# Second attention: scores of four blocks as quads of 32-row products, output products by quarters

### What is the reference?

```python
def _L1_xattn_ref(hidden_states, encoder_hidden_states, wq, wk, wv, wo, ln_w):
    ...
    q = q.transpose(0, 2, 1, 3)
    k = jnp.repeat(k, N_REP, axis=1)      # 8 key heads, each for 4 query heads
    v = jnp.repeat(v, N_REP, axis=1)
    scores = jnp.einsum('bhqd,bhkd->bhqk', q, k) / np.sqrt(HEAD_DIM).astype(np.float32)
    attn = jax.nn.softmax(scores.astype(jnp.float32), axis=-1).astype(q.dtype)
    out = jnp.einsum('bhqk,bhkd->bhqd', attn, v)
    out = out.transpose(0, 2, 1, 3).reshape(B, Qlen, HIDDEN)
    return jnp.einsum('bqh,dh->bqd', out, wo)
```

### What was edited?

Blocks 8 to 11 are laid out anew. Instead of two pairs (each one query part, 64-row products), a quad multiplies one query part's four 32-row quarters with the keys, one quarter into each of the four banks; two quads fill the left and the right halves of the four banks. A block is then a pair of key heads for two query parts, and its output products go half to output 0 and half to output 1, so that both outputs are complete with the fourth block. The signal that scores are there is given by the second quad alone. The copies of outputs 0 and 1 wait for that fourth block; the copy of output 1 now stands ahead of block 15's exps. In TensorE's stream the later score pairs and the first output-weight product change places.

```diff
@@ -60,6 +60,9 @@
 
 
 S_LEAD = 4
+
+
+QUARTERS = P // SLOT
 
 
 def flamingo_block(nc, t):
@@ -205,8 +208,6 @@
                     queries, keys = q0[:, at], k0[:, :, at]
                 else:
                     pe.wait_ge(S["q1"], b // 2 + 1)
-                    if b == 0:
-                        pe.wait_ge(S["k1b"], 1)
                     queries, keys = q1[:, b // 2, :], k1b[:, :, :]
                 for two in range(2):
                     heads = slice(2 * two, 2 * two + 2)
@@ -217,6 +218,20 @@
                                   start=True, stop=True)
                         if two == 1:
                             last.then_inc(S["scores"], 1)
+
+            def score_quad(rep):
+
+                pe.wait_ge(S["q1"], rep + 1)
+                if rep == 0:
+                    pe.wait_ge(S["probs"], BANKS)
+                    pe.wait_ge(S["k1b"], 1)
+                for quarter in range(QUARTERS):
+                    rows = slice(quarter * SLOT, (quarter + 1) * SLOT)
+                    heads = slice(quarter % 2 * 2, quarter % 2 * 2 + 2)
+                    last = mm(SC[quarter][:, rep * HALF:(rep + 1) * HALF].rearrange("p (h j) -> p h j", h=2),
+                              q1[rows, rep, :], k1b[rows, heads], start=True, stop=True)
+                    if rep == 1:
+                        last.then_inc(S["scores"], 1)
 
             def transposes(n):
                 if n < BANKS:
@@ -268,17 +283,28 @@
                     if b % 2 == 0 and pair >= 2:
                         pe.wait_ge(S["on0"], pair - 1)
                 else:
-                    if n == BANKS:
-                        pe.wait_ge(S["gelu"], 2)
                     out = O1[pair % 2][:, 0:P]
-                    if b % 2 == 0 and pair >= 2:
+                    if b % 2 == 0:
                         pe.wait_ge(S["o1"], pair - 1)
-                    if b == 0 or b == 2:
-                        pe.wait_ge(S["q1"], 3 + pair)
                 for h in range(BH):
                     v = v0[:, b // GROUPS, b % GROUPS, h, :] if n < BANKS else v1[:, b % 2 * BH + h, :]
                     last = mm(out[h * SLOT:(h + 1) * SLOT, :], v, probt[:, n % 2, h * P:(h + 1) * P],
                               start=b % 2 == 0, stop=b % 2 == 1)
+                last.then_inc(S["pv"], 1)
+
+            def quarter_values(n):
+
+                quarter = n - BANKS
+                pe.wait_ge(S["probt"], n + 1)
+                if quarter == 0:
+                    pe.wait_ge(S["gelu"], 2)
+                    pe.wait_ge(S["q1"], REP)
+                for rep in range(2):
+                    for two in range(2):
+                        h = quarter % 2 * 2 + two
+                        at = slice((2 * rep + two) * P, (2 * rep + two + 1) * P)
+                        last = mm(O1[rep][h * SLOT:(h + 1) * SLOT, 0:P], v1[:, quarter // 2 * BH + h, :],
+                                  probt[:, n % 2, at], start=quarter < 2, stop=quarter >= 2)
                 last.then_inc(S["pv"], 1)
 
             def out0_flip(w):
@@ -447,23 +473,29 @@
                     last.then_inc(S["xht_mm"], 1)
             q1_mm(0)
             q1_mm(1)
-            score_pair(BANKS)
+            score_quad(0)
+            score_quad(1)
             q1_mm(2)
-            score_pair(BANKS + 2)
             q1_mm(3)
-            for n in range(BANKS, 2 * BANKS):
-                if n % 2 == 0 and n + S_LEAD < 2 * BANKS:
-                    score_pair(n + S_LEAD)
-                if n == 2 * BANKS - 1:
-                    last_transposes(n)
-                else:
-                    transposes(n)
-                if n > BANKS:
-                    values(n - 1)
-                if n == 2 * BANKS - 3:
-                    wo_mm(0)
-                if n == 2 * BANKS - 2:
-                    wo_mm(1)
+            transposes(BANKS)
+            score_pair(BANKS + QUARTERS)
+            transposes(BANKS + 1)
+            quarter_values(BANKS)
+            score_pair(BANKS + QUARTERS + 2)
+            transposes(BANKS + 2)
+            quarter_values(BANKS + 1)
+            transposes(BANKS + 3)
+            quarter_values(BANKS + 2)
+            transposes(BANKS + 4)
+            quarter_values(BANKS + 3)
+            wo_mm(0)
+            transposes(BANKS + 5)
+            values(BANKS + 4)
+            transposes(BANKS + 6)
+            values(BANKS + 5)
+            wo_mm(1)
+            last_transposes(2 * BANKS - 1)
+            values(BANKS + 6)
             values(2 * BANKS - 1)
             wo_mm(2)
             wo_mm(REP - 1)
@@ -508,7 +540,7 @@
                 last.then_inc(S["probs"], 1)
 
             def o1_copy(rep):
-                act.wait_ge(S["pv"], BANKS + 2 * rep + 2)
+                act.wait_ge(S["pv"], BANKS + max(2 * rep + 2, QUARTERS))
                 act.activation(o1[:, rep, :], O1[rep % 2][:, 0:P], ACT.Copy).then_inc(S["o1"], 1)
 
             def out0_copy(w):
@@ -617,7 +649,9 @@
                 probs(n)
                 if n == 2 * BANKS - 3:
                     o1_copy(0)
-            for rep in range(1, REP):
+                if n == 2 * BANKS - 2:
+                    o1_copy(1)
+            for rep in range(2, REP):
                 o1_copy(rep)
             for h in range(2):
                 act.wait_ge(S["xlt_mm"], h + 1)
```

### Where does the old version spend its time?

One profiled execution on the slowest core, in us unless ns is written; L12 is line 12 of the kernel. 1 busy time (PEld: TensorE's weight loads), 2 busy tenths in 40 slices (PEclk: granted clock), 3 DMA queues, 4 the chain that ended last, 5 costly groups with the idle time before them and its releaser, 6 DMA issues.

```text
span 68.5 us, 1315 instructions; the slowest of 8 cores (67.9 to 68.5 us)
## 1 busy us (share of the span) xinstructions
PE 58.6 (85%) x431; PEld 36.1 (53%) x431; DVE 46.6 (68%) x122; ACT 39.5 (58%) x146; POOL 27.2 (40%) x42
## 2 busy tenths in 40 slices
PE   4994997799979797998998999997999998988530
PEld 1332665555636365934565878764655453354300
DVE  0057889967998986996699528468998944192350
ACT  0710329999996969692894104999999311041100
POOL 6403003898999996300000700079678500003000
PEclk9999999999999999999999999999999999999999
DMA  0968899999971000000000000000000000000003
GB/s 0 269 73 179 209 353 410 416 347 257 319 287 54 0 5 0 0 0 0 10 0 0 0 0 0 0 0 0 0 0 10 0 0 0 0 0 0 0 20 133
DMA packets 2183, 5.74 MB, mean 84 GB/s; under 512 B 383, under 2 KB 832, under 8 KB 1922
## 3 DMA queue, kind: packets, MB, share of 16 engines
q1 hardware_dynamic: 1886, 5.52, 26.5%
q10 hardware_dynamic: 292, 0.15, 0.7%
HBM read 5.41 MB, written 0.26 MB: 83 GB/s over the span
## 4 chain that ended last, share of the span: by engine, by line
PE 52%; DVE 23%; ACT 7%; issue 5%; DMA 5%; POOL 3%; DVEq 1%
PE SC L216 10%; PE PT L235 6%; PE SC L348 6%; DMA x<-in_x 5%; DVE probt L713 4%; DVE nmax L702 4%; PE O L280 3%; PE O L332 3%; ACT prob L502 3%; PE SC L322 3%; PE A L280 2%; DVE bn L637 2%; POOL rs L905 2%; PE PT L482 2%; PE SC L405 2%
## 5 line engine op out<-in xcount | busy, mean ns | idle before, releaser
L504 ACT ACTIVATE prob<-SC,nmax 128x128 f32<-128x128 f32 x32 | 11.4, 461 | 2.8 <-DVE nmax L702 2.8
L702 DVE TENSOR_REDUCE nmax<-SC 128x4 f32<-128x512 f32 x16 | 10.7, 683 | 3.2 <-PE SC L216 3.1
L905 POOL TENSOR_TENSOR rs<-ve,halfm 128x1 f32<-128x1 f32 x4 | 2.3, 580 | 20.4 <-DVE ve L641 18.9
L502 ACT ACTIVATE prob<-SC,nmax 128x128 f32<-128x128 f32 x32 | 9.2, 469 | 2.0 <-DVE nmax L702 2.0
L910 POOL TENSOR_TENSOR prob<-prob,prec 128x512 f32<-128x512 f32 x7 | 7.2, 1041 | 7.1 <-DVE prec L707 7.1
L235 PE MATMUL PT<-w,prob 128*128 128x128 f32 x56 | 9.1, 286 | 0.9 <-POOL prob L910 0.4
L713 DVE COPY probt<-PT 128x512 f32<-128x512 f32 x14 | 9.5, 679 | 0.4 <-PE PT L235 0.3
L504 ACT ACTIVATION_READ_ACCUMULATOR prob<-SC,nmax 128x1 f32 x32 | 9.3, 301 | 0.0
L235 PEld LDWEIGHTS PT<-w,prob 128*128 128x128 f32 x56 | 5.9, 140 | 4.9 <-ACT prob L502 1.7
L192 PE MATMUL SC<-warm_src 128*128 128x512 bf16 x19 | 6.0, 465 | 0.9 <-POOL warm_src L947 0.9
L216 PE MATMUL SC<-k,q 64*128 64x256 f32 x32 | 4.3, 399 | 0.5 <-ACT prob L502 0.5
(11 more groups left out here) (176 smaller groups left out, 113.2 us busy)
## 6 DMA issues: line engine op xcount, KB each, us to landing
wf<-in_wf SPq DMA_DIRECT2D x2, 512.0 KB, 9.0
wq<-in_wq SPq DMA_DIRECT2D x1, 1024.0 KB, 10.7
wo<-in_wo SPq DMA_DIRECT2D x1, 1024.0 KB, 12.3
wkv<-in_wkv SPq DMA_DIRECT2D x1, 512.0 KB, 10.4
wlow<-in_wlow SPq DMA_DIRECT2D x1, 272.0 KB, 12.3
x<-in_x SPq DMA_DIRECT2D x1, 256.0 KB, 3.4
ctxn<-in_ctxn SPq DMA_DIRECT2D x1, 256.0 KB, 8.9
ctxt<-in_ctxt SPq DMA_DIRECT2D x1, 256.0 KB, 10.6
```

What stands on the lines that cost most here:

```text
L502: last = act.activation(out, src, ACT.Exp, bias=nmax[:, n, h:h + 1])
L504: last = act.activation(out, src, ACT.Exp, bias=nmax[:, n, h:h + 1], accum_out=psum_[:, n - BANKS, h:h + 1])
L702: dve.tensor_reduce(nmax[:, n, :], SC[n % S_BANKS][:, :].rearrange("p (h j) -> p h j", h=BH), AX_X, ALU.max, negate=True).then_inc(S["nmax ...
```

### How fast was the old version?

| | before |
|---|---|
| time, median of 3 runs | 70.67 us (70.6 to 70.82) |
| the profiled execution | 70.7 us; span 68.5 us on the slowest core (67.9 to 68.5) |
| PE busy | 58.6 us (85%) |
| VectorE (DVE) busy | 46.6 us (68%) |
| ScalarE (ACT) busy | 39.5 us (58%) |
| GpSimd (POOL) busy | 27.2 us (40%) |
| chain that ended last | PE 52%; DVE 23%; ACT 7% |
| exps of the second attention (L504) | 32 in 11.4 us, after 2.8 us idle |
| their scores (L216) | 32 instructions, 4.5 us |

### What was predicted before the run?

The prediction took a relay with never-resting ScalarE as the bound: a 1.9 us stall plus 0.2 for the second copy, partly absorbed, put the last transposes 1.1 us late; 70.67 + 1.0 = 71.7 us, range 71.1 to 72.5.

### Did it help?

Run time went up by 3.0%.

| | before | after |
|---|---|---|
| time, median | 70.69 us (70.6 to 70.82, 4 runs) | 72.89 us (72.83 to 72.9, 4 runs) |
| ratio, with 95% interval | | 1.0305 (1.0286 to 1.0324) |
| span of the slowest core in the profile | 68.5 us | 70.7 us |
| VectorE busy | 46.6 us (68%) | 46.2 us (65%) |
| ScalarE busy | 39.5 us (58%) | 39.6 us (56%) |

What follows compares the result with a forecast made beforehand.

Steps and rivals of the forecast that it cites:

- The main cause: ScalarE before the copy of output 0: stands from about 50.4 to 52.3, 1.9 us, waiting for the fourth output product.
- The quads: TensorE's first scores: both quads take about one pair's 1.13 us; roughly 1.1 us of work goes where exps don't wait.
- The step that failed: Fourth block's output product on TensorE: stays at 52.07, behind a VectorE copy of 51.33 to 52.01 that can hardly come earlier.
- The tail: End of the second attention: last normalisation ends near 56.7 instead of 54.85, last transposes near 57.3, 1.1 us late.
- 1.4 us of slack: Before the last transposes: TensorE reached them at 56.22, 1.4 us after they were ready, so part of the delay is absorbed.
- The second way: TensorE's tail: block 14's transposes wait for normalisation (about 55.3), then 0.6 transposes, 0.4 values, 1.0 second output-weight product.
- the 1.06 of the prediction: TensorE's tail: the first output-weight product, 1.06 us at 53.41, leaves the stretch before the last transposes.
- The prediction's own last step: After the last transposes: the rest follows as before, so 70.67 + 1.0 = 71.7 us.

### Why the prediction missed

**The main cause.** ScalarE copies output 0 ahead of the exps of block 14, and with the change that copy waits for the fourth block's output products. ScalarE, which had run its exps without a gap, stands 2.77 us. In the kernel before, the same late wait alone (with idle products that keep TensorE's clock) gave 72.78 us against 70.66, and the whole change gives 72.89 against 70.69. The near equality is partly luck: in the whole change the copy came about 0.9 us later still, and the first output-weight product, moved ahead, gave 0.7 us back behind it. With both copies moved behind the last exps, the changed kernel took 71.91 us. The prediction named this cause.

**The quads: right.** It said that both quads together take about one old pair's 1.13 us, and that the 1.1 us of TensorE's work saved lie where the exps do not wait for it. They took 1.17 us, the first exp moved from 42.13 to 42.23, and TensorE stood 1.21 us before block 8's transposes. The Trainium skill, "TensorEngine Tiling (Array Packing)", section "Key Properties", says that different tiles can load weights and multiply in parallel; the trace agrees, with sixteen 32-row instructions in 1.17 us beside eight 64-row ones in 1.13.

**The step that failed: when the fourth block's output products come.** The prediction put them where block 11's products had stood before, at 52.07, and the copy at 52.3, for a stall of 1.9 us; it said that VectorE's copy of that block "can hardly come earlier" and priced nothing that makes it later. The copy of output 0 started at 53.47, 1.17 us later than forecast, and ScalarE stood 2.77 us (counted from 50.70, where its last record ends; from 50.4, as the forecast counts, 3.1 us). The 1.17 us are, from the rows, about: the old products ended at 52.5 and not at 52.3 (0.2, a term that the prediction read too small); VectorE's copy of block 11 started at 51.94 instead of 51.33 (0.61) and ended at 52.62; TensorE was ready only at 52.79 (0.17); and the products then took to about 53.4, 0.2 longer than before. With both parts below undone and the copies behind the exps, block 11's products started at 52.02, the old place, so these two parts are all that made them start late. Two parts of the change stand behind the last three:

- *Slower output products.* A block's four output products had taken 0.36 us, four column groups side by side. The quarter layout sends two to each of two banks in the same two groups, and they take 0.57 us. Four blocks pay that ahead of the copy, 0.21 us each. With output 1's products moved to the other two groups the time fell from 72.89 to 72.39 us and the stall from 2.77 to 2.20. The Trainium skill, "TensorE: Matmul & The Clock Gate", section "Why this matters for your kernels", advises to put each small product's output at its own 32 partitions so that each lands in a distinct column group; the trace agrees, with 0.36 us beside 0.57.
- *The turn of the scores.* The change issues the third scores pair behind block 8's transposes. It moved from 45.09 to 45.71, the fourth pair from 48.19 to 48.84, and the row maximum of block 14, which stands ahead of block 11's copy on VectorE, from 49.35 to 50.01. With the third pair put first again the time fell to 72.32 us and the stall to 2.22. The prediction wrote nothing of this part of the change.

The diff showed both parts. The old output products (0.43 us a block in the trace before, with four groups side by side) warned of the first, and block 8's transposes (0.66 us there) ahead of the pair bounded the second.

**The tail: the sum held, its slack did not.** The prediction let 1.4 us of slack ahead of the last transposes absorb part of the delay. It then went another way: block 14's transposes wait for their late normalisation, and 0.6, 0.4 and 1.0 us follow to the last transposes. The second way is what ran: 56.53, 57.11, 57.47, 58.43. TensorE's wait of 0.64 us stood one step earlier, before block 12's output products at 56.00. Their copy was held on VectorE behind the reciprocals of block 14, a link that the prediction does not have; GpSimd's normalisation of block 14 ended at 56.47, so both links gave nearly the same date. The slack absorbed nothing: with the late copy alone, block 12's products and the last transposes both came 2.02 us later. What lowered the end was the first output-weight product, which left the stretch from block 12's products to the last transposes: 2.43 us instead of 3.17, so 0.74 us and not the 1.06 of the prediction. Against the forecast everything came 1.1 to 1.2 us late (the copy at 53.47 for 52.3, the last exp at 56.20 for 55.0, the last transposes at 58.43 for 57.3), and 72.89 is 1.2 us above 71.7: the one late date runs through to the end. (The prediction's own last step rounds 57.3 less 56.22, which is 1.1, to 1.0.)

**What is left of the change when its losses are undone.** With copies behind the last exps, four column groups, the old turn of the scores and the first output-weight product back in place, the kernel took 71.42 us, 0.76 above before. There TensorE stands 0.66 us because block 12's products need the bank of output 0, whose copy is now behind the exps, as the trace has it; no run moved that copy alone from there. So both outputs being complete only with the fourth block costs at both places tried: a copy ahead of the exps of block 14 stalls ScalarE, and one behind all exps holds back TensorE. Whether a copy in between costs nothing stays open.

### What carries over to other kernels?

An instruction that waits in the stream of a busy engine delays all that stands behind it, ready or not: when a change makes a result complete later, look first at who reads it and what stands behind the reader, then at the bank that it keeps. To date the new moment, price every part of the change that lies on the way to it and do not carry over the old date: here slower products and one changed turn of the scores made it about 1 us later than the old place. An experiment that adds the suspected wait alone to the old kernel prices it more cleanly than one that takes it out of the new one, where the next limit hides a part. Compare its inner dates too: here the two prices were equal to 0.1 us and made of different terms.

### What did the runs show of the hardware?

- TensorE's clock fell behind a gap of two microseconds on some cores. With the late copy alone in the kernel before, TensorE stood 2.01 us on core 0 and on core 3; core 0 kept 1.0, while core 3 went to 0.50 from about 55.5 to 59.0 us, and its last transposes came 17.71 us after its first exp (59.08 less 41.37) instead of 16.12. In timed executions the spans reached 73.6 us at a mean clock of 0.94. With six unread products in the gap, TensorE waited 0.70 us there and no core's mean clock in the profile was under 0.995. In the changed kernel TensorE's longest wait was 1.21 us, and the profiled core's clock is 1.0 in both windows from 40 to 60 us.
- With a block's products of 128x32 in four different column groups, those into the second bank start 0.02 us after those into the first (50.12 and 50.14). With the second bank's in the same two groups as the first's, they start 0.24 us after (48.28 and 48.52).
- ScalarE and VectorE did not take a later instruction past a waiting one. ScalarE ran no exp in the 2.77 us before the copy of output 0; VectorE copied block 12, whose transposes had ended at 52.87, only at 55.27, behind block 14's reciprocals (55.17), which had waited 2.56 us for ScalarE. The Trainium skill, "TensorE: Matmul & The Clock Gate", section "Architectural detail: the array is 16× 32×32, not 1× 128×128", calls these two engines strict first-in first-out; the trace agrees, with block 14's row maximum written at 50.70 and its first exp at 53.64, behind the copy, and with VectorE's 55.27 behind 55.17.
